# Expert stage of a decoder block on one core: four result buffers, index and x + b2 on VectorE, weight copies ahead of results

## What was changed

There are four `yo` buffers and four semaphores `b_sc` instead of two, so the result of block s waits for the scatter of block s - 4. The index and `x + b2` are made by VectorE instead of GpSimd, by the same operation. In the loop VectorE's order is now: weight copy of block s, `x + b2` if it is due, result of block s - 3, index of block s - 2. GpSimd has the scatters alone, and no longer waits for the routing tables. At the end SyncE waits for the last four scatters.

```diff
-        yo = [sb(f"yo{p}", [P, P]) for p in range(2)]
+        yo = [sb(f"yo{p}", [P, P]) for p in range(4)]
...
-        pool.wait_ge(s_table, 10)
...
-        b_sc = count("b_sc", 16, 2)
+        b_sc = count("b_sc", 16, 4)
...
         def dve_expert_out(s):
             p, b = s % 2, s % 4
-            dve.wait_ge(*b_sc(s - 2))
+            dve.wait_ge(*b_sc(s - 4))
             dve.wait_ge(*b_y(s))
-            dve.tensor_tensor(yo[p][:, :], bank[:, 4 + p, 0:P], we[b][:, B2:B2 + P], ALU.add).then_inc(b_yo.of(s), 1)
-
-        def pool_expert_rows(s):
-            pool.wait_ge(*b_ld(s))
-            pool.wait_ge(*b_sc(s - 4))
-
-            pool.tensor_scalar(ix2[s % 4][:, :], xrow[s % 4][:, P + 1:P + 2], code[:, order[s]:order[s] + 1], xrow[s % 4][:, P:P + 1],
+            dve.tensor_tensor(yo[b][:, :], bank[:, 4 + p, 0:P], we[b][:, B2:B2 + P], ALU.add).then_inc(b_yo.of(s), 1)
+
+        def dve_expert_rows(s):
+            dve.wait_ge(*b_ld(s))
+            dve.wait_ge(*b_sc(s - 4))
+
+            dve.tensor_scalar(ix2[s % 4][:, :], xrow[s % 4][:, P + 1:P + 2], code[:, order[s]:order[s] + 1], xrow[s % 4][:, P:P + 1],
                                ALU.is_equal, ALU.add).then_inc(b_ix.of(s), 1)
...
-        def pool_x(q):
+        def dve_x(q):
             x_q = x2b[:, q * MT:(q + 1) * MT, :]
-            pool.wait_ge(*x_ld(q))
-            pool.tensor_tensor(x_q, x_q, brow("b2"), ALU.add).then_inc(x_b.of(q), 1)
+            dve.wait_ge(*x_ld(q))
+            dve.tensor_tensor(x_q, x_q, brow("b2"), ALU.add).then_inc(x_b.of(q), 1)
 
         for s in range(NBLK + 3):
             if s % 8 == 0 and s // 8 < NS:
                 sp_x(s // 8)
+            if s < NBLK:
+                dve_expert_weights(s)
             if s % 8 == 6 and s // 8 < NS:
-                pool_x(s // 8)
+                dve_x(s // 8)
             if s >= 3:
                 pe_expert_out(s - 3)
                 dve_expert_out(s - 3)
+            if 2 <= s < NBLK + 2:
+                dve_expert_rows(s - 2)
+            if s >= 3:
                 pool_expert_out(s - 3)
             if s < NBLK:
                 sp_expert(s)
                 pe_expert_turn(s)
                 act_expert_turned(s)
-                dve_expert_weights(s)
-                pool_expert_rows(s)
             if 1 <= s <= NBLK:
                 pe_expert_in(s - 1)
                 act_expert(s - 1)
-        for s in range(NBLK - 2, NBLK):
+        for s in range(NBLK - 4, NBLK):
             sp.wait_ge(*b_sc(s))
```

More of the change, by code:

```diff
@@ L1113, in pool_expert_out @@
             pool.wait_ge(*b_yo(s))
-            pool.indirect_dma_start(ydst[:, :], bass.IndirectOffsetOnAxis(ix2[s % 4][:, :], 0), yo[s % 2][:, :],
+            pool.indirect_dma_start(ydst[:, :], bass.IndirectOffsetOnAxis(ix2[s % 4][:, :], 0), yo[s % 4][:, :],
                                     None).then_inc(b_sc.of(s), 16)
```

## The program it belongs to

```python
h = layernorm(x + o, g1, b1)
probs = jax.nn.softmax(h @ wg, axis=-1)
topv, topi = jax.lax.top_k(probs, K)          # K = 2 of E = 8 experts
topv = topv / topv.sum(-1, keepdims=True)
w = (topv[..., None] * jax.nn.one_hot(topi, E, dtype=h.dtype)).sum(-2)
h1 = jax.nn.gelu(jnp.einsum('bsd,edf->ebsf', h, w1) + bb1[:, None, None, :])   # F = 512
y = jnp.einsum('ebsf,efd->ebsd', h1, w2) + bb2[:, None, None, :]
moe = jnp.einsum('ebsd,bse->bsd', y, w)
return layernorm(h + moe, g2, b2)             # and outside: _layernorm(x + ffn(x))
```

## Baseline

| | us |
|---|---|
| median of 3 runs (lowest, highest) | 1430.68 (1429.87, 1431.65) |
| the profiled execution's own time | 1430.61 |
| its span in the profile | 1429.3 |
| TensorE busy (share of the span) | 1083.5 (76%) |
| GpSimd busy | 1012.3 (71%) |
| VectorE busy | 930.3 (65%) |
| ScalarE busy | 798.2 (56%) |
| mean granted clock of TensorE | 0.814 |

### One profiled run, no edit

How to read it: one execution, slowest core, us unless ns; L and a number is a source line. 1 busy time by engine, 2 the same in 40 slices (tenths; PEclk the granted TensorE clock), 3 DMA queues, 4 the chain that set the end, 5 groups by cost and what they waited for, 6 DMA issues and landing times. The chain is left out here.

```text
span 1429.3 us, 45221 instructions
## 1 busy us (share of the span) xinstructions
PE 1083.5 (76%) x17314; PEld 758.0 (53%) x17314; DVE 930.3 (65%) x2328; ACT 798.2 (56%) x1768; POOL 1012.3 (71%) x1032
## 2 busy tenths in 40 slices
PE   5877777778888888899888888741888988888440
PEld 2544444445555555555554455531878887778100
DVE  3677677786666667668888989642444455445685
ACT  2233333368887888788665665310555555545255
POOL 2677777775666665555677878875787888878698
PEclk9677777777777778899988988655999999999655
DMA  4344221212232232222212122111222222221353
GB/s 112 84 131 117 85 62 51 62 47 61 63 86 80 79 86 63 66 67 55 62 49 69 58 62 64 36 44 53 63 74 66 69 72 71 72 68 54 110 149 102
DMA packets 136018, 104.37 MB, mean 73 GB/s; under 512 B 19307, under 2 KB 130412, under 8 KB 135772
## 3 DMA queue, kind: packets, MB, share of 16 engines
q1 hardware_dynamic: 127388, 84.10, 21.5%
q0 software_dynamic: 8416, 17.38, 3.6%
HBM read 37.38 MB, written 26.75 MB: 45 GB/s over the span
## 5 line engine op out<-in xcount | busy, mean ns | idle before, releaser
L719 POOL TENSOR_TENSOR Plo<-P 128x1024 f16<-128x1024 f32 x192 | 363.7, 1894 | 251.4 <-ACT P L680 174.2
L1087 ACT ACTIVATE G<-bank,we 128x128 f32<-128x128 f32 x540 | 154.1, 368 | 143.9 <-PE bank L1064 143.9
L1114 POOL DMA_INDIRECT expert_rows<-yo,ix x135 | 170.9, 1266 | 42.1 <-POOL ix L1108 23.5
L465 PE MATMUL bank<-Vh,P 64*128 64x17 f16 (+1 forms) x3072 | 141.3, 171 | 69.5 <-POOL Plo L719 69.2
L1064 PE MATMUL bank<-hTb,we 128*128 128x128 f32 x1080 | 153.6, 287 | 44.1 <-issue 28.0
L465 PEld LDWEIGHTS bank<-Vh,P 64*128 64x128 bf16 x3072 | 124.2, 96 | 95.4 <-issue 47.0
L769 DVE TENSOR_REDUCE mx<-bank 128x16 f16<-128x1024 f32 x128 | 156.9, 1226 | 16.2 <-PE bank L422 14.0
L1096 DVE COPY we<-wx 128x1156 f32 x135 | 122.2, 905 | 68.6 <-DVE yo L1102 61.1
L1064 PEld LDWEIGHTS bank<-hTb,we 128*128 128x128 f32 x1080 | 135.0, 196 | 58.8 <-issue 36.2
L641 ACT ACTIVATE Kz<-kh,col 128x512 f16<-128x512 f16 x256 | 163.1, 713 | 0.1
L737 POOL DMA_INDIRECT block_rows<-xs,slots x128 | 130.0, 1016 | 37.1 <-issue 34.7
(11 more groups left out here) (159 smaller groups left out, 2391.2 us busy)
## 6 DMA issues: line engine op xcount, KB each, us to landing
Qz<-qh SPq DMA_DIRECT2D x192, 64.0 KB
Kst<-kh SPq DMA_DIRECT2D x192, 64.0 KB, 2.0
xrow<-block_rows SPq DMA_DIRECT2D x135, 65.0 KB
y_t<-expert_rows SPq DMA_DIRECT2D x16, 512.0 KB, 4.1
Qz<-ql SPq DMA_DIRECT2D x96, 64.0 KB
Kst<-kl SPq DMA_DIRECT2D x96, 64.0 KB, 2.0
xs<-x SPq DMA_DIRECT2D x16, 256.0 KB, 3.4
cg<-ctxt SPq DMA_DIRECT2D x16, 256.0 KB, 3.1
```

Source lines behind the costliest of these rows:

```text
L465: pe.matmul(o, up[rows_b, cs], Vh[g % 3][rows_b, t, c, 0:nv], start=True, stop=False)
L719: pool.tensor_tensor(Plo[n % 2][:, :], P32[n % 2][:, :], upper(n), ALU.subtract).then_inc(f_Pl.of(n), 1)
L1087: i = act.activation(G[b][:, c, :], bank[:, 2 + p, c * P:(c + 1) * P], ACT.Gelu_apprx_tanh, bias=we[b][:, B1 + c:B1 + c + 1])
L1114: pool.indirect_dma_start(ydst[:, :], bass.IndirectOffsetOnAxis(ix2[s % 4][:, :], 0), yo[s % 2][:, :], None).then_inc(b_sc.of(s), 16)
```

## A guess before measuring

Waits bound the expert stage: VectorE's result behind scatters, with GpSimd in the loop. 1008.25 + 132 x 1.90 + 23.0 + 5.3 = 1287.35 against 1323.90, 36.5 us less: 1394.1 us, range 1376 to 1418.

## On the chip

New time over old: 0.9688, so faster.

The changed kernel took 1385.73 us in the median (1381.49 to 1389.5, 4 runs) against 1431.16 (1429.87 to 1432.28, 4 runs): ratio 0.9688, 95% interval 0.9659 to 0.9716, so 45.4 us less. The forecast was 1394 us, 36.5 us less, with a range of 1376 to 1418. The shown profile's span is 1384.3 us.

What follows compares the result with a forecast made beforehand.

Steps and rivals of the forecast that it cites:

- The bound: Expert stage: no engine full; VectorE's result waits for scatters (88.2 us), GpSimd feeds the same loop at 2.0 us a block.
- The wait for the scatter: VectorE's result add: with four result buffers its 88.2 us of waiting behind scatters goes, late transfers included.
- TensorE's pace of 1.90 us: Undisturbed expert block on TensorE: 0.89 + 0.89 + 0.11 to 0.13 us, against 2.39 us a block before.
- Index on VectorE: The 128 x 1 index instruction moved to VectorE: taken as 0.15 us, with 1.04 us kept as a rival.
- Loop of 5.43 us, 0.27 us to spare: Row load, transpose, products, result, index: closes over three blocks, hidden behind TensorE's 5.70 us.
- Late loads, 23.0 us, and `x + b2`, 5.3: Costs added to the blocks: 18 fetches delaying row loads by 1.55 - 0.27 us; sixteen VectorE adds 0.60 late, less 0.27.
- Ramp: First three blocks, on TensorE at a granted clock of 0.64 in both kernels: block 2's result stays at 1008.25.
- The sum: Last second products at 1287.35 instead of 1323.90, 36.5 us less, so 1394.1 us for the kernel.
- The index held by the scatter: Rival: VectorE's index waits out a scatter, 1.92 us a block, 1406 us; chance 0.28, shared with copy and scatter alternating.
- The copy behind the scatter: Rival: VectorE's weight copy falls behind the scatter, block 2.74 us, 1477 us; slower 0.07, alternating (about 1411) within 0.28.
- 0.11 us decides: Weight copy starts at 0.97 us, scatter at 1.08 after the result's start; this gap settles which goes first.
- The fetches miss the loads: Rival: instruction fetches don't delay row loads, 23.0 us less, 1371 us; chance 0.12.

Runs made afterwards that it cites:

- index_later: Changed kernel with the index made one turn later, in turn s - 3 instead of s - 2: 1480.63 us, ratio 1.0377.
- rows_eight: Changed kernel with eight row buffers instead of four, so the load waits for the index of s - 8: 1365.96 us, ratio 0.9566.
- x_on_pool: Changed kernel with x + b2 back on GpSimd, index still on VectorE: 1392.39 us, ratio 0.976.

## Review

### Why the prediction was right, and where it was off

- *The bound.* Right: the scatter wait and GpSimd, in series. By the medians of time, buffers alone took 18.9 us off, the engine moves alone 19.5, both with the new order 45.4.
- *The wait for the scatter.* It went as forecast: the list of waits of the changed kernel has no line of `yo` behind a scatter.
- *TensorE's pace of 1.90 us.* Measured 1.89; it was the pace of all undisturbed blocks.
- *Index on VectorE.* I took 0.15 us, it took 0.265. The sum didn't suffer, as the index starts 0.21 us after its `yo` starts, before that is over: 0.48 us from the start of one to the end of the other, as forecast (0.29 + 0.04 + 0.15).
- *Loop of 5.43 us, 0.27 us to spare.* The mechanism is shown by `index_later` (2.75 us a block from it and a forecast of 363 us, 364.5 measured) and from the other side by `rows_eight`. A size was off: the usual load of 1.80 us instead of 1.89 leaves some 0.1 more. SyncE's wait for the index, named as new in the forecast, was there before too (120 times); the lead behind it is what changed.
- *Late loads, 23.0 us, and `x + b2`, 5.3.* These terms were too large. Together they came to 17.0 us. For the loads I had every one of 18 fetches cost 1.28 us. There were 19 fetches and 16 waits, 11.8 us on the matmul row and 15.5 on the weight load's. Each of the 16 waits ends with a load that took 2.2 to 3.9 us, none with a usual one; together these loads are 20.6 us over 16 times 1.80, of which 17.0 show, so the loop hid about 0.2 us of each. `x + b2` came to nearly nothing: each add makes the next load be issued 0.34 us late (2.23 us after the one before instead of 1.89), which the loop hides. Of the 16 loads that were waited for only one, issued at 1145.94, was also late by an add.
- *Ramp* (from the first row load to the third block's second products). Taken as unchanged; it was 2.2 us shorter in the pair of profiles compared. In this profile the second block's second products already ran at full clock (1.06 us at 1009.95, where they took 1.35 at 1006.06). The second profile of before had a ramp of 11.7 us too (998.37 to 1010.08), so this is no effect of the change that these runs show.
- *The sum.* 266.75 us for the 132 blocks against 279.1 forecast, 12.3 less, is the error. In the median 8.3 of it are seen, 1385.7 against 1394; the stage's later start (5.8 us) less the shorter ramp (2.2) hides most of the rest, and that part of the agreement is luck.
- *The index held by the scatter.* It wasn't: 112 of the 135 index instructions started while a scatter ran, and all took 0.26 to 0.27 us. By the Trainium skill ("SBUF — State Buffer", Who interferes with whom) `tensor_scalar` takes the shared ports only when its operands meet the conditions of a mode that uses both ports; no row here shows it doing so with one column.
- *The copy behind the scatter.* "0.11 us decides" was wrong. Mostly the copy starts first, 0.08 us ahead (1127.71, 1127.79), its mean is 764 ns, and the scatter pays, 1.40 us in the mean. But ten copies did start behind a scatter's start, by up to 0.30 us, and they took 0.76 to 0.79 us; those scatters ended 0.12 to 0.17 us after the copy. In the kernel before, six that started 0.58 us inside a scatter took 0.75 us, and eleven that started 0.69 to 0.83 us inside took 1.13 to 1.28. So the same section's rule, that the second is blocked for the whole of the first, fits the last group and not the other two.
- *The fetches miss the loads.* No: 16 waits.

### What to carry to other kernels

When a wait is taken away, follow the freed loop to the next thing that closes it: here a tiny instruction that releases a buffer for a load, moved from four turns of lead to two (4.0 us from issue to use down to 2.3). It cost 17 us that one more buffer, or the instruction one place earlier in the order, gives back, and one place later it would have cost 98.

A part that shows no gain may be covered by another lack: test it again in the kernel from which that lack is gone. Two parts in series (buffers, engine) each looked like less than half of the gain alone.

Give a prefetch one turn of lead more than its usual latency asks, for transfers that come late.

### What the hardware showed beside

- The row load of 65 KB lands after 1.80 us in the median, but 11 of 135 after 2.9 to 3.9, by the landings in the trace of the changed kernel. The late ones go with 16 KB instruction fetches on q8, 19 in 267 us, that start within 1.1 us of the load's issue (14 of them, loads of 2.2 to 3.6 us). The 256 KB loads of x, also once in eight turns, are a rival, but the nine row loads beside one of them and no fetch took 1.82 us in the median and 2.2 at most. That a fetch holds the load's share on one DMA engine is read from the timing, and wasn't tested.
- VectorE's copy of 128 x 1156 beside GpSimd's add of 128 x 512 took 1.28 to 1.65 us instead of 0.76 (thirteen times in `x_on_pool`); beside a scatter it lost time only where it started late inside it (above).
- The kernel before, unchanged, took 315.65 us for its 132 blocks in one execution and 310.2 in another; the four kernels whose TensorE never waits for a load took 249.70 to 249.76. In these runs the loop of waits varied and the full engine didn't.
